# Rows of the stacked q and k operands: block by block, or interleaved by block over 96 partitions

## What was changed

Block j of the stack went to 16 neighbouring partitions, 16j to 16j+15. Now it goes to partitions j, j+6, j+12, ..., j+90. Both `qs` and `ks` are laid out so, so each matmul sums the same 96 products of rows in another order. Number, size, source and order of the DMAs stay, and so do all other instructions.

```diff
                 for j in blocks(x, part):
-                    rows = slice(DH * j, DH * j + DH)
+                    rows = slice(j, R_POS, BLOCKS)
                     dst = self.qs[rows, half] if x == "q" else self.ks[rows, a % 2, :, self.columns(n)]
                     move(dst.rearrange("i (h f) c -> i h f c", f=F), self.parts[x][:, part])
```

## The computation

```python
q, k, v = split_heads(x @ Wq + bq), split_heads(y @ Wk + bk), split_heads(y @ Wv + bv)
att = jnp.einsum('bhqd,bhkd->bhqk', q, k) / math.sqrt(HEAD_D)      # HEAD_D = 16
att = jax.nn.softmax(att + bias_or_mask, axis=-1)
y = jnp.einsum('bhqk,bhkd->bhqd', att, v)
return y.transpose(0, 2, 1, 3).reshape(b, t, N_EMBD) @ Wo + bo
```

## The kernel as it stood

| | |
|---|---|
| time, median of 3 | 403.02 us (400.79 to 403.71) |
| profiled execution's span (slowest core) | 402.9 us; cores 394.7 to 402.9 us |
| PE busy | 340.6 us (85%) |
| DVE busy | 285.7 us (71%) |
| ACT busy | 226.7 us (56%) |
| POOL busy | 97.1 us (24%) |
| SP's DMA queue | 30964 packets, 23.81 MB, 37.0% of 16 engines' span |
| chain that ended last | PE 41%, DVE 24%, DMA 14%, ACT 8%, issue 6%, SPq 4% |
| of it, DMA `ks<-parts_k` and `qs<-parts_q` | 8% and 3% |

### Profiler output for the unedited kernel

One profiled execution on the slowest core, in us unless ns is written; L12 is line 12 of the kernel. 1 busy time (PEld: TensorE's weight loads), 2 busy tenths in 40 slices (PEclk: granted clock), 3 DMA queues, 4 the chain that ended last, 5 costly groups with the idle time before them and its releaser, 6 DMA issues.

```text
span 402.9 us, 7206 instructions; the slowest of 8 cores (394.7 to 402.9 us)
## 1 busy us (share of the span) xinstructions
PE 340.6 (85%) x2618; PEld 198.5 (49%) x2618; DVE 285.7 (71%) x638; ACT 226.7 (56%) x494; POOL 97.1 (24%) x94
## 2 busy tenths in 40 slices
PE   1933698599999999989995989999999999996574
PEld 0722454366455444568784655554454434452343
DVE  4584638174599697341532787997999999999585
ACT  1232155355657868743350364476789889983442
POOL 1473031230001000012420120020154557565000
PEclk9985899599999999999999888999999999999859
DMA  7389949595215300224699493005006000000001
GB/s 195 87 105 146 147 61 230 85 113 83 28 20 157 42 4 2 89 69 118 85 116 153 147 119 31 2 10 74 3 2 80 2 1 3 3 2 0 0 0 54
DMA packets 33382, 26.88 MB, mean 67 GB/s; under 512 B 3882, under 2 KB 31786, under 8 KB 33322
## 3 DMA queue, kind: packets, MB, share of 16 engines
q1 hardware_dynamic: 30964, 23.81, 37.0%
q0 software_dynamic: 2384, 2.62, 3.9%
HBM read 14.95 MB, written 0.52 MB: 38 GB/s over the span
## 4 chain that ended last, share of the span: by engine, by line
PE 41%; DVE 24%; DMA 14%; ACT 8%; issue 6%; SPq 4%; POOL 2%; ACTq 0%; DVEq 0%; POOLq 0%
DMA ks<-parts_k 8%; PE e L1265 8%; PE acc L1304 7%; PE bank L1237 6%; PE bank L1205 6%; DVE bank L1008 5%; DVE top L1011 5%; SPq L629 4%; DVE wprobs L782 3%; PE bank L1322 3%; ACT probs L849 3%; DMA qs<-parts_q 3%; PE bank L1335 2%; ACT bank L859 2%; DMA ident<-in_ident 2%
## 5 line engine op out<-in xcount | busy, mean ns | idle before, releaser
L849 ACT ACTIVATE probs<-e 128x512 f32<-128x512 f32 x224 | 118.1, 565 | 37.3 <-PE e L1268 16.3
L1011 DVE TENSOR_REDUCE top<-bank 128x1 f32<-128x512 f32 (+3 forms) x152 | 90.4, 653 | 26.3 <-PE bank L1241 19.7
L1265 PE MATMUL e<-qs,ks 101*128 101x256 bf16 x448 | 82.0, 272 | 8.3 <-DMA qs<-mrows 6.2
L1237 PE MATMUL bank<-ks,qs 98*128 98x512 bf16 (+3 forms) x256 | 72.8, 354 | 19.0 <-DMA qs<-in_slopes 12.7
L1265 PEld LDWEIGHTS e<-qs,ks 101*128 101x128 bf16 x448 | 35.3, 99 | 52.0 <-ACT probs L849 21.3
L782 POOL TENSOR_TENSOR wprobs<-probs,gT 128x512 f32<-128x512 f32 x32 | 44.4, 1398 | 52.3 <-ACT probs L849 28.5
L1304 PE MATMUL acc<-probs,v 128*32 128x256 f32 (+1 forms) x640 | 49.2, 379 | 0.2 <-ACT probs L849 0.2
L1237 PEld LDWEIGHTS bank<-ks,qs 98*128 98x128 bf16 x256 | 24.3, 102 | 48.9 <-issue 26.1
L1008 DVE CUSTOM_DVE_ANT_0 bank<-bank,mneg 128x512 f32<-128x512 f32 x64 | 42.6, 711 | 2.6 <-PE bank L1237 2.5
L732 POOL TENSOR_SCALAR veps<-mv 128x2 f32<-128x2 f32 x12 | 3.0, 253 | 142.7 <-DVE mv L942 142.7
L859 ACT ACTIVATE bank<-bank,top 128x512 f32<-128x512 f32 x48 | 31.8, 669 | 1.2 <-DVE top L1008 1.2
(11 more groups left out here) (122 smaller groups left out, 512.7 us busy)
## 6 DMA issues: line engine op xcount, KB each, us to landing
qs<-parts_q SPq DMA_DIRECT2D x48, 128.0 KB, 5.0
ks<-parts_k SPq DMA_DIRECT2D x48, 128.0 KB, 6.2
weights<-in_w_attn SPq DMA_DIRECT2D x8, 512.0 KB, 6.1
ffn_area<-in_w SPq DMA_DIRECT2D x2, 1024.0 KB, 7.7
bias_row<-in_b_attn SPq DMA_DIRECT2D x4, 256.0 KB, 8.4
gT<-in_gT SPq DMA_DIRECT2D x1, 1024.0 KB, 5.3
ffn_area<-in_w_down POOLq DMA_DIRECT2D x1, 768.0 KB, 19.0
x<-in_x SPq DMA_DIRECT2D x2, 256.0 KB, 5.0
```

The costliest lines, as they stand in the source:

```text
L849: nc.scalar.activation(self.probs[:, u % PROBS, 2 * i:2 * i + 2, q0:], self.e[(2 * u + i) % E_BANKS][:, :, q0:], ACT.Exp, scale=ISCALE).th ...
L1011: ins = nc.vector.tensor_reduce(out, bank[:, 0:keys * len(heads)].rearrange("p (h c) -> p h c", c=keys), AX.X, ALU.max)
L1237: ins = mm(bank[:, k * keys:(k + 1) * keys], self.qs[0:K_SEARCH, half_of(n), h, qt * P:(qt + 1) * P], self.ks[0:K_SEARCH, attention_of(n) ...
L1265: ins = mm(e[:, hh, q0:], self.ks[0:K_ALL, attention_of(n) % 2, h, kt * P:(kt + 1) * P], self.qs[0:K_ALL, half_of(n), h, q0:], start=hh == ...
```

## A guess before measuring

The prediction took the kernel to be bound by landing of stacking DMAs, slowed by writing into few neighbouring partitions; three waits shortened by 3.8, 3.2 and 4.2 us, less about 2 us, took 403 to 394 us, range 386 to 401 us.

## Measured

Change in run time: -2.6%.

The kernel took 392.22 us (median of 4, 390.88 to 393.1) against 403.37 us for the kernel before beside it: the medians lie 11.2 us apart, and the ratio is 0.974, 95% interval 0.969 to 0.979, so 2.6% less. The prediction of 394 us with a range of 386 to 401 us held it. The profiled execution's slowest core spans 389.6 us, its cores 383.6 to 389.6 us.

What follows compares the result with a forecast made beforehand.

Steps and rivals of the forecast that it cites:

- The backlog: Twelve stacking transfers of one unit take 11.8 us against 7.3 us of issue: 4.5 us behind; without it landing nears 3.6 us.
- First wait: First of three times the chain waits for a k stack: 7.37 us falls to 3.6, so 3.8 us less.
- Second wait: Second chain wait for a k stack, 9.22 us, also queued behind unchanged weight loads: expected to fall by 3.2 us.
- Waits for q stacks: Chain waits for q stacks elsewhere: TensorE is busy through most of them, so little is to be had.
- Third wait: Third chain wait for a k stack, 10.35 us, also queued behind unchanged weight loads: expected to fall by 4.2 us.
- the 2 us taken back for other waits: About 2 us deducted from the 11.2 us summed over three k stack waits, for other waits ending right behind.

## Review

### Why the prediction was right, and where its terms were off

**The main cause.** A stacking transfer of 128 KB to 16 neighbouring partitions was bound by its writes. While mostly stacks moved, the kernel before settled at 94 to 131 GB/s, in the mean 112, with the DMA queue full (share 110.7% of the engines' time in the stretch from 24 to 34 us); with the rows spread they moved at about 200 GB/s with the queue at 69.7%. Source, size, packets and number were the same, so neither reading nor fixed costs of packets were the bound. With the higher rate the stacks, and the weight load queued behind them, landed sooner, and the kernel went from 403.4 to 392.2 us. Spreading each transfer over only 32 partitions, in steps of two, gave the same rate and the same time (393.8 and 392.0 us), so what counts is how many neighbours share a transfer and not the reach over 96 partitions. Reversing the places of the blocks, each still on 16 neighbours, gave 114 GB/s and 405.0 us, as long as the kernel before took on that chip. So another order of rows in the sums brings nothing; the score matmuls have a median of 272 ns and the search matmuls of 379 ns in both traces. The first 1.25 us of stacks moved at 164 to 209 GB/s before the rate fell; no run shows why.

The Trainium skill, page "SBUF — State Buffer", section "Door 1: The DMA port swizzle", says that four neighbouring partitions share a port, that DMA bandwidth goes with the number of ports reached, and that a port is good for 27.2 GB/s. Its table has four ports and about 109 GB/s for 16 neighbours; for 16 rows two apart over 32 partitions its mapping gives eight ports, an estimate of 218 GB/s. The settled rates agree nearly: 112 GB/s in the mean, a little above the 109, and about 200 GB/s with the queue no longer full. The first 1.25 us, at up to 209 GB/s, does not fit it. Which partitions share a port no run here shows.

**The rate counts, and not spread rows alone.** With spread rows but each transfer issued in two halves, the issue held the stacks at 105 GB/s, the first scores came at 51.95 us (kernel before 53.05, after 46.35) and the kernel took 417.8 and 419.2 us: spread rows without the rate do not bring the gain. With the same split and neighbouring rows the stacks moved at 104 GB/s and the kernel took 425.3 us. So 6.8 us of the 11.2 us stay. A single landing of 64 KB takes 0.6 us longer on neighbours (2.6 against 2.0 us), and a weight load that shares the queue with them lands 6.5 against 5.4 us after its issue; whether the 6.8 us come from nothing else is open. The split has a cost of its own besides, SP's issue, so this pair of runs is no clean test of the rate.

**The backlog: the mechanism as predicted, its size too small.** The prediction said that issue at 0.606 us runs ahead of a service of 0.98 us, and that the landing would fall from a median of 6.2 us towards 3.6 us, the shortest seen before. The 0.98 us came from a stretch that also held the context load; at the settled 112 GB/s one transfer of 131 KB took 1.17 us. The landing fell further than predicted, to 2.6 us, and even the shortest is now 2.3 us: the shortest landing before held the slow writing too. What bounds now is the issue: 131 KB in 0.61 us is 215 GB/s.

**First wait: 3.8 us predicted, 6.7 us measured (median of cores); a term too small.** On core 7 the first scores came 8.05 us sooner (53.13 to 45.08 us in the chain), in three pieces. The first search matmul starts 4.75 us sooner (36.56 to 31.81; 4.4 us in the median of cores): this is the term that the prediction had, at 3.8 us. Then a weight load stood in the same queue behind the stacks. It is issued at 38.90 us, lands 8.6 us later, and the projection that needs it starts at 47.55 us. SP's timeline and the DMAs of 22 to 45 us, before:

```profile
38.90 0.60 SPq L629 DMA_DIRECT2D weights<-in_w_attn  x1
```
```profile
weights<-in_w_attn SPq DMA_DIRECT2D x1, 512.0 KB, 8.6
```

and after, where the load lands before TensorE comes to the projection:

```profile
34.27 0.71 SPq L629 DMA_DIRECT2D weights<-in_w_attn  x1
```
```profile
weights<-in_w_attn SPq DMA_DIRECT2D x1, 512.0 KB, 6.0
```

The projection starts 6.33 us sooner, so this is 1.6 us more. And on this core it then runs faster. The chain's piece and core 7's stretch with just this projection (start:end length, busy PE, PEld, DVE, ACT, POOL, granted clock, DMA share, GB/s), before:

```profile
47.55 5.38 PE bank L1205 x16
```
```profile
47.55:52.93 5.38, 5.38 (x18) 4.19 (x18) 0.00 (x0) 0.00 (x0) 0.00 (x0) 0.68 0.97 100
```

and after:

```profile
41.22 3.65 PE bank L1205 x16
```
```profile
41.22:44.87 3.65, 3.65 (x19) 2.96 (x18) 1.72 (x5) 0.37 (x1) 0.00 (x0) 1.00 0.44 79
```

The same 16 matmuls take 5.38 us at a granted clock of 0.68 of full speed, partly at the lower level of 1.2 GHz, and 3.65 us at 1.00, at 2.4 GHz. That gives 1.7 us on this core. It is tempting to put it down to the 1.95 us that TensorE had sat idle before the projection, but other cores speak against that. Core 1 before, and core 2 after, in PE's timeline (in brackets the idle time ahead):

```profile
47.67 3.69 PE L1205 MATMUL bank<-ctxT,weights 128*128 128x256 f32 x16 [1.99 <-DVE top L1011]
```
```profile
41.94 5.41 PE L1205 MATMUL bank<-ctxT,weights 128*128 128x256 f32 x16
```

Core 1 of the kernel before was fast after the same idle time, and core 2 of the kernel after was slow without any. So what set the clock here stays open, and core 7 shows more of it than most: in the median of cores the projection starts 5.84 us sooner (47.68 to 41.84 us), and only some 0.9 us of the 6.7 us are won between its start and the first scores. The kernel with the first attention alone interleaved kept all of the gain up to here (first scores at 46.0 us), and it was 10.05 us ahead at the end.

**Second wait: 3.2 us predicted, 3.55 us measured.** From the first scores to the residual add of the first unit it is 26.64 us before and 23.09 us after. The k stacks waited for here, issued from 59.37 us on after the twelve of the first attention, are already those of the second. Interleaving the first attention alone shortened this piece by 2.3 us, and the three later ones alone by 1.8 us, so both seem to have a part in it. A wait is left there: the chain after shows a DMA of 6 KB for the maxima that takes 8.29 us, issued behind five k stacks while a GpSimd queue loads the gated layer's weights.

```profile
58.51 8.29 DMA qs<-mrows
```

**Waits for q stacks: little predicted, none measured.** Between 70 and 205 us the gain stays at 10.2 to 10.7 us. TensorE is busy through them: on the slowest core of the kernel before the chain has two such waits, from 99.27 and from 273.56 us, and TensorE works for 5.48 of 5.52 us and for 5.34 of 5.51 us of them.

**Third wait: 4.2 us predicted, 1.8 us measured by the end; a term too large.** The k stacks did leave the chain. It held one more of them just ahead of the third wait, which the prediction left out:

```profile
201.44 5.48 DMA ks<-parts_k
```

Before, the searches that wait for these stacks start at 217.43 us in the median of cores, 2.7 us behind the start of the gated layer's last add (214.72 us); after, at 204.35 us, 0.2 us ahead of it (204.55 us). But right behind it stands the layer norm of the next unit. The chain after:

```profile
208.03 0.70 DVE x L1055
208.76 0.76 DVE bn L938 x2
210.18 0.72 POOL rstd L734
211.81 0.93 PE bank L1188 x4
```

From the start of that add to this transpose it was 5.38 us in the median of cores (7.0 us on core 7) and is 3.8 us on each of the eight. Taking the stacks away could give no more than 1.6 us here in the median, since add, statistics, `rstd` and norm take the 3.8 us. I had priced the length of a DMA in the chain, and not the gap to the next releaser.

**The sum.** Predicted 3.8 + 3.2 + 4.2 less 2 to give back, 9 us. Measured by medians of cores 6.7 + 3.55 + 1.8 = 12.05 us (11.95 with rounding and the flat middle), and 11.2 us in the times. That the total was near is in part luck: the first term was too small by 2.9 us and the third too large by 2.4 us, which nearly cancel, and the 2 us taken back for other waits, which made the forecast 2.2 us short in the times, rested on no row.

### What to carry to other kernels

Where DMAs within the chip write few neighbouring partitions, compare their GB/s with the pace of issue, and look whether the queue's share is full. If matmuls only need the same rows on both operands, place rows apart: steps of two and of six cost no instruction and raised the rate here from 112 to about 200 GB/s. Price a DMA wait by the releaser that would stand next, count what queues behind it (weights, small DMAs), and measure stage by stage over all cores.

### What the runs showed that I had not expected

A stacking transfer to 16 neighbours took 1.17 us at 112 GB/s, and steps of only two partitions lifted that to about 200 GB/s. Splitting transfers in two, without a byte more but with 38644 packets in place of 30964, cost 5.2% (425.3 us); SP's issue of about 0.6 us each became 22% of the chain, where it was 4%. And the same 16 matmuls of the first projection took 3.7 us on some cores and 5.4 us on others, of one kernel in one execution, at granted clocks of 1.00 and 0.68.
